# Rounding x and the first weights to posits in 16 bits, with a sticky last bit from ScalarE

## What was changed

The magnitude is no longer a float32 copy in the place of x: ScalarE takes the upper 16 bits of each x as a bf16 number and writes its absolute value to a bf16 tile of its own (three buffers). A third pass of ScalarE takes the sign (0 or 1) of the lower 16 bits, and VectorE sets the last bit of the clipped magnitude by an "or" with it, so that the rounding sees whether anything lay below. The large number, the sum and the difference are bf16, in place; the factor 2 of the magnitude and the factor 0.25 of conv 0's evacuation go, with other constants. The buffer of x is free once ScalarE has read it.

```diff
+        mag = sb("mag", [P, MBUFS, XMAX], BF16)
+        low = sb("low", [P, 2, XMAX], U16)
-        big = sb("big", [P, XMAX], F32)
+        big = sb("big", [P, XMAX], BF16)
-        rnd = sb("rnd", [P, XMAX], BF16)
...
+        def half_of(u, e):
+            src, n = unit(u)
+            return src.bitcast(U16).rearrange("p (n e) -> p n e", e=2)[:, 0:n, e]
...
-                    sp.wait_ge(rnd_ready, k - XBUFS + 2)
+                    sp.wait_ge(sticky_ready, k - XBUFS + 2)
+                    sp.wait_ge(sgn_ready, k - XBUFS + 2)
...
             def sign_and_magnitude(u):
                 src, n = unit(u)
+                if u >= MBUFS:
+                    act.wait_ge(q_ready, u - MBUFS + 1)
+                act.activation(mag[:, u % MBUFS, 0:n], half_of(u, 1).bitcast(BF16), ACT.Abs).then_inc(mag_ready, 1)
                 if u >= SBUFS:
                     act.wait_ge(q_ready, u - SBUFS + 1)
                 act.activation(sgn[:, u % SBUFS, 0:n], src[:, 0:n], ACT.Sign).then_inc(sgn_ready, 1)
-                act.activation(src[:, 0:n], src[:, 0:n], ACT.Abs, scale=2.0).then_inc(mag_ready, 1)
+                if u >= 2:
+                    act.wait_ge(odd_ready, u - 1)
+                act.activation(low[:, u % 2, 0:n], half_of(u, 0), ACT.Sign).then_inc(sticky_ready, 1)
...
             def front(u):
...
-                dve.tensor_scalar(m, m, 2.0 ** -11, 2.0 ** 13, ALU.max, ALU.min).then_inc(clipped, 1)
+                dve.tensor_scalar(m, m, LOWEST, HIGHEST, ALU.max, ALU.min).then_inc(clipped, 1)
                 dve.wait_ge(clipped, u + 1)
-                high = src.bitcast(U16).rearrange("p (n e) -> p n e", e=2)[:, 0:n, 1]
-                dve.tensor_scalar(exps[:, u % 2, 0:n], high, 0x7F80, None, ALU.bitwise_and).then_inc(exps_ready, 1)
+                dve.tensor_scalar(e, m.bitcast(U16), 0x7F80, None, ALU.bitwise_and).then_inc(exps_ready, 1)
+                dve.wait_ge(sticky_ready, u + 1)
+                dve.tensor_tensor(m.bitcast(U16), m.bitcast(U16), odd, ALU.bitwise_or).then_inc(odd_ready, 1)
 
             def back(u, dst, twice):
...
-                dve.tensor_scalar(f, f, 146.0 * 128, 150.0 * 128 + 96, ALU.add, ALU.min).then_inc(prec_ready, 1)
+                dve.tensor_scalar(f, f, FIRST_REGIME, NO_FRACTION, ALU.add, ALU.min).then_inc(prec_ready, 1)
                 dve.wait_ge(prec_ready, u + 1)
-                dve.scalar_tensor_tensor(g, f.bitcast(BF16), 1.0, e.bitcast(BF16), ALU.add, ALU.mult).then_inc(big_ready, 1)
+                dve.tensor_tensor(g, f.bitcast(BF16), e.bitcast(BF16), ALU.mult).then_inc(big_ready, 1)
                 dve.wait_ge(big_ready, u + 1)
+                dve.wait_ge(odd_ready, u + 1)
                 dve.tensor_tensor(m, m, g, ALU.add).then_inc(tot_ready, 1)
                 dve.wait_ge(tot_ready, u + 1)
-                dve.tensor_tensor(rnd[:, 0:n], m, g, ALU.subtract).then_inc(rnd_ready, 1)
+                dve.tensor_tensor(m, m, g, ALU.subtract).then_inc(rnd_ready, 1)
                 dve.wait_ge(rnd_ready, u + 1)
                 dve.wait_ge(sgn_ready, u + 1)
-                a, c = rnd[:, 0:n], sgn[:, u % SBUFS, 0:n]
+                a, c = m, sgn[:, u % SBUFS, 0:n]
```

More of the change, by code:

```diff
@@ L59 @@
 SBUFS = 3
+MBUFS = 3
+LOWEST, HIGHEST = 2.0 ** -12, 2.0 ** 12
+FIRST_REGIME, NO_FRACTION = 130.0 * 128, 134.0 * 128 + 31
 BIG, SMALL = BANDS * 2 * HALF, BANDS * 2 * QUAD
@@ L159, in build_program @@
         clipped = sem("clipped")
+        sticky_ready = sem("sticky_ready")
+        odd_ready = sem("odd_ready")
         exps_ready = sem("exps_ready")
@@ L450, in evacuate_aligned @@
                     act.wait_ge(read_out[2], c - 2)
-                act.activation(chunk_i(0, c), banks_by_row(0, c), ACT.Identity, bias=b[:, 0:1], scale=0.25
+                act.activation(chunk_i(0, c), banks_by_row(0, c), ACT.Identity, bias=b[:, 0:1], scale=1.0
                                ).then_inc(read_out[0], 1)
@@ L542, in front @@
                     return
-                src, n = unit(u)
-                m = src[:, 0:n]
+                n = unit(u)[1]
+                m, e, odd = mag[:, u % MBUFS, 0:n], exps[:, u % 2, 0:n], low[:, u % 2, 0:n]
                 dve.wait_ge(mag_ready, u + 1)
-                dve.tensor_scalar(m, m, 2.0 ** -11, 2.0 ** 13, ALU.max, ALU.min).then_inc(clipped, 1)
+                dve.tensor_scalar(m, m, LOWEST, HIGHEST, ALU.max, ALU.min).then_inc(clipped, 1)
                 dve.wait_ge(clipped, u + 1)
-                high = src.bitcast(U16).rearrange("p (n e) -> p n e", e=2)[:, 0:n, 1]
@@ L549, in front @@
-                dve.tensor_scalar(exps[:, u % 2, 0:n], high, 0x7F80, None, ALU.bitwise_and).then_inc(exps_ready, 1)
+                dve.tensor_scalar(e, m.bitcast(U16), 0x7F80, None, ALU.bitwise_and).then_inc(exps_ready, 1)
+                dve.wait_ge(sticky_ready, u + 1)
+                dve.tensor_tensor(m.bitcast(U16), m.bitcast(U16), odd, ALU.bitwise_or).then_inc(odd_ready, 1)
             def back(u, dst, twice):
-                src, n = unit(u)
-                m, e, f, g = src[:, 0:n], exps[:, u % 2, 0:n], dist[:, u % 2, 0:n], big[:, 0:n]
+                n = unit(u)[1]
@@ L554, in back @@
+                m, e, f, g = mag[:, u % MBUFS, 0:n], exps[:, u % 2, 0:n], dist[:, u % 2, 0:n], big[:, 0:n]
                 dve.wait_ge(dist_ready, u + 1)
-                dve.tensor_scalar(f, f, 146.0 * 128, 150.0 * 128 + 96, ALU.add, ALU.min).then_inc(prec_ready, 1)
+                dve.tensor_scalar(f, f, FIRST_REGIME, NO_FRACTION, ALU.add, ALU.min).then_inc(prec_ready, 1)
                 dve.wait_ge(prec_ready, u + 1)
-                dve.scalar_tensor_tensor(g, f.bitcast(BF16), 1.0, e.bitcast(BF16), ALU.add, ALU.mult).then_inc(big_ready, 1)
+                dve.tensor_tensor(g, f.bitcast(BF16), e.bitcast(BF16), ALU.mult).then_inc(big_ready, 1)
@@ L723, in _ @@
             steps = {1: 0, 3: 0}
-            pool.memset(middle[:], -63.75 * 128).then_inc(middle_ready, 1)
+            pool.memset(middle[:], -63.25 * 128).then_inc(middle_ready, 1)
             pool.iota(ramp[:], pattern=[[1, TABLE]], base=0, channel_multiplier=0).then_inc(ramp_ready, 1)
```

## The computation

```python
def posit_round(x, n, es):              # n = 8, es = 1
    sgn = jnp.sign(x)
    ax = jnp.clip(jnp.abs(x), minpos, maxpos)          # 2^-12 .. 2^12
    e_tot = jnp.floor(jnp.log2(ax))
    k = jnp.floor(e_tot / two_es)
    rlen = jnp.where(k >= 0, k + 2.0, -k + 1.0)
    fbits = jnp.maximum(n - 1.0 - rlen - es, 0.0)
    scale = jnp.exp2(e_tot)
    step = jnp.exp2(fbits)
    frac = jnp.round((ax / scale - 1.0) * step) / step
    q = jnp.clip((1.0 + frac) * scale, minpos, maxpos)
    return jnp.where(x == 0, jnp.zeros_like(x), sgn * q)
...
# x: (32, 16, 256, 256) float32; every convolution is 3x3, 16 to 16 channels, same size
x = conv(posit(x), posit(W0)) + b0
x = conv(relu(conv(x, w1) + b1), w2) + b2 + x      # layer 1
x = conv(relu(conv(x, w3) + b3), w4) + b4 + x      # layer 2
x = x + position_bias(rows, columns)               # layer 3, a small MLP of the distance
```

## Where the time went without the edit

| | us |
|---|---|
| device time, median of 3 (lowest, highest) | 490.77 (490.59, 491.47) |
| the profiled execution: span of its slowest core | 490.2 |
| spans of all eight cores in it | 487.2 to 490.2 |
| TensorE (PE) busy with matmuls | 429.8 |
| VectorE (DVE) busy | 326.9 |
| ScalarE (ACT) busy | 276.2 |
| GpSimd (POOL) busy | 89.8 |
| PE busy from 0 to 34.7 us | 3.2 |
| PE busy from 34.7 to 152 us (117.3 us) | 98.0 |
| PE busy from 152 to 353 us (201 us) | 197.1 |
| PE busy from 353 us to the end (137 us) | 131.4 |

### Profiler output for the unedited kernel

One profiled execution on the slowest core, in us unless ns is written; L12 is line 12 of the kernel. 1 busy time (PEld: TensorE's weight loads), 2 busy tenths in 40 slices (PEclk: granted clock), 3 DMA queues, 4 the chain that ended last, 5 costly groups with the idle time before them and its releaser, 6 DMA issues.

```text
span 490.2 us, 16716 instructions; the slowest of 8 cores (487.2 to 490.2 us)
## 1 busy us (share of the span) xinstructions
PE 429.8 (88%) x7624; PEld 164.1 (33%) x7624; DVE 326.9 (67%) x479; ACT 276.2 (56%) x434; POOL 89.8 (18%) x154
## 2 busy tenths in 40 slices
PE   0027589697999999999999999999999999999995
PEld 0002123232334433333343333343334333334451
DVE  3999939599649687686959494949686632233414
ACT  5664685869057492929485656658483626153530
POOL 0001424311160202122120115010411111021010
PEclk9999789898989999999999999999999999999998
DMA  7422211100320505050505022231402020202014
GB/s 187 165 86 88 88 44 46 44 3 1 70 106 22 156 3 174 3 173 3 174 4 147 30 66 109 51 127 40 115 3 87 3 88 3 87 3 88 35 56 172
DMA packets 15622, 36.16 MB, mean 74 GB/s; under 512 B 2240, under 2 KB 3008, under 8 KB 15552
## 3 DMA queue, kind: packets, MB, share of 16 engines
q1 hardware_dynamic: 15552, 35.10, 22.8%
HBM read 18.31 MB, written 16.78 MB: 72 GB/s over the span
## 4 chain that ended last, share of the span: by engine, by line
PE 61%; DVE 25%; issue 6%; ACT 6%; DMA 1%; POOL 1%; ACTq 0%; SPq 0%; DVEq 0%; POOLq 0%
PE psum L316 35%; PE psum L334 24%; DVE t L609 6%; DVE big L558 4%; DVE rnd L562 4%; DVE x_in L560 4%; DVE x_in L546 2%; ACT sgn L417 2%; ACT x_in L418 2%; PE psum L297 2%; DVE exps L549 1%; DVE dist L556 1%; DMA x_in<-in_x 1%; ACT t L463 1%; ACT t L451 1%
## 5 line engine op out<-in xcount | busy, mean ns | idle before, releaser
L316 PE MATMUL psum<-t,w 64*64 64x512 f32 (+1 forms) x2112 | 235.8, 591 | 1.8 <-DVE t L609 1.8
L334 PE MATMUL psum<-t,w 32*32 32x512 f32 (+2 forms) x4224 | 158.1, 615 | 21.5 <-ACT t L451 5.7
L463 ACT ACTIVATE t<-psum,b 128x2048 f32<-128x2048 f32 (+35 forms) x50 | 53.2, 1098 | 156.3 <-PE psum L316 84.5
L316 PEld LDWEIGHTS psum<-t,w 64*64 64x64 f32 x2112 | 77.2, 134 | 157.9 <-issue 150.0
L334 PEld LDWEIGHTS psum<-t,w 32*32 32x32 f32 x4224 | 67.8, 105 | 98.4 <-issue 68.1
L695 POOL TENSOR_SCALAR t<-t,cst 128x4 f32<-128x4 f32 (+2 forms) x100 | 46.9, 497 | 285.6 <-ACT t L463 219.5
L483 ACT ACTIVATE hid<-logs,ml,norm 128x64 f32<-128x64 f32 (+31 forms) x256 | 89.7, 447 | 5.7 <-PE psum L316 5.7
L625 DVE SCALAR_TENSOR_TENSOR o<-psum,b_out,t 128x256 f32<-128x256 f32 (+31 forms) x126 | 51.3, 479 | 29.1 <-PE psum L316 16.8
L609 DVE SCALAR_TENSOR_TENSOR t<-psum,b,t 128x512 f32<-128x512 f32 x64 | 43.6, 743 | 28.4 <-PE psum L334 14.6
L599 DVE TENSOR_SCALAR t<-psum,b 128x1024 f32<-128x1024 f32 (+17 forms) x25 | 22.2, 913 | 50.3 <-PE psum L316 27.9
L546 DVE TENSOR_SCALAR x_in<-x_in 128x1032 f32<-128x1032 f32 (+1 forms) x34 | 23.2, 683 | 39.3 <-ACT x_in L418 39.3
(11 more groups left out here) (41 smaller groups left out, 108.1 us busy)
## 6 DMA issues: line engine op xcount, KB each, us to landing
out<-o SPq DMA_DIRECT2D x64, 256.0 KB, 3.4
x_in<-in_x SPq DMA_DIRECT2D x28, 516.0 KB, 5.4
x_in<-in_x SPq DMA_DIRECT2D x6, 387.0 KB, 6.9
w<-in_w SPq DMA_DIRECT2D x4, 192.0 KB, 6.9
raw<-in_w SPq DMA_DIRECT2D x1, 192.0 KB, 2.5
cst<-in_const SPq DMA_DIRECT2D x1, 130.5 KB, 5.6
scl<-in_scalars SPq DMA_DIRECT2D x1, 1.5 KB, 5.6
ml<-in_mlp SPq DMA_DIRECT2D x1, 1.5 KB, 5.6
```

The source lines that it names most:

```text
L316: mm = pe.matmul(put[HALF * z:HALF * (z + 1), 2 * band + p, lo:lo + n], big_w[lanes, band, dx], cols(src, lanes, 2 * band + z), start=begi ...
L334: mm = pe.matmul(put[at:at + QUAD, 2 * band + p, lo:lo + n], small_w[lanes, band, dx], cols(src, lanes, 2 * band + z), start=begin and dx ...
L463: a = act.activation(t[l][:, slots, PITCH + at:PITCH + at + m], banks(l, i)[:, slots, off:off + m], ACT.Relu, bias=b[:, l:l + 1])
```

## Timing with the edit

New time over old: 0.9641, so faster.

The changed kernel takes 473.57 us (473.36 to 473.82, 4 runs) against 491.03 us before: the ratio is 0.9641, 95% interval 0.9628 to 0.9655, so 17.5 us were won, where 10.4 had been forecast. The profiled execution spans 472.0 us on its slowest core.

What follows compares the result with a forecast made beforehand. TensorE, nearly full after the first 150 us, bounds the kernel, so only its idle time there can be won: 4.1 - 1 + 2.5 + 0.8 + 4.0 = 10.4 us, giving 480.4 us, range 475 to 486.

Steps and rivals of the forecast that it cites:

- The start: Before the first convolution, where TensorE waits 20.1 us for the first rounded x: 4.1 us sooner (4.9 less 0.8).
- VectorE's passes over four halves and the weights: Before the first convolution: four smaller halves and the weights, about 1.1 and 0.5 us less each, 4.9 us won.
- ScalarE's third pass: Before the first convolution: it comes before the "or" and before the distance, giving back 0.8 us.
- The waits after the start: Once the convolutions run: 2.5, 0.8 and 4.0 us won, 1 us lost.
- 2.5 us wait for an evacuation: TensorE's wait for a VectorE evacuation behind two rounding halves: it comes 2.9 us earlier, removing the 2.5 us.
- an exponent that is ready sooner: After the start: an exponent ready sooner wins some 0.8 us.
- 4.0 us of waits for residual sums: TensorE's waits of 2.2 + 1.8 us for residual sums standing behind the rounding in VectorE's order: all go.
- the extra ScalarE pass: While the pipeline fills: another ScalarE pass of about 1.0 us stands ahead of an evacuation, 1 us lost.
- The step that failed: Over the whole kernel: only TensorE's waits were summed, each at its own length, with no term for matmul time.
- The rival that the prediction named: Extra ScalarE pass delays evacuations 1 us in each of 13 rounds, residual sums no earlier: about 500 us; slower 0.06.

## Looking back

### Why the prediction was right in direction and too small

**The main cause.** The kernel became 17.5 us faster because VectorE's rounding of a half job became shorter, from 6.3 to about 4.9 us, with the three wide passes (the large number, its addition and its subtraction) at 0.70 in place of 1.24 us. That is shown: with about 1.4 us of VectorE time per half job given back and everything else of the change kept, the kernel took 495.1 us (one execution) in place of 473.6, and every wait of TensorE for VectorE returned. Given back in the first 14 of 35 units alone it took 484.1 us, so the start and the filling of the pipeline account for about half of what VectorE's time is worth and the full rounds for the other half.

**The start.** The forecast was 4.1 us sooner: 4.9 us from VectorE's passes over four halves and the weights, less 0.8 us for ScalarE's third pass. The first convolution began at 27.1 in place of 31.6 us on the slowest cores, 4.5 us sooner (4.6 as a mean of the eight): right. Both parts fit as well: with VectorE's time given back it began 5.2 and 5.6 us later in two runs, and without ScalarE's pass 0.8 us sooner.

**The waits after the start.** The prediction removed the 2.5 us wait for an evacuation that stood behind two rounding halves, 0.8 us for an exponent that is ready sooner, and the 4.0 us of waits for residual sums, and lost 1 us to the extra ScalarE pass: 6.3 us. TensorE's idle time after its start shrank by 6.4 us (10.9 in all, with the 4.5 of the start): right in sum, and each wait moved that way. The 2.5 us and the 4.0 us are gone, the waits for ScalarE's half of conv 3's evacuations went from 4.2 to 3.2 us, and the wait for conv 0's second evacuation grew from 5.7 to 6.6 us. That the waits for residual sums go with VectorE's length is shown: at the old length, with the extra ScalarE pass, TensorE waited 9.3 us for them.

**ScalarE's extra pass.** Priced at 0.8 us at the start and 1 us in the filling; without the pass the kernel takes 2.7 us less, 0.8 of them at the start. So it costs half as much again as forecast, and the miss lies behind the start.

**The step that failed.** The forecast took TensorE's matmuls as they were and added up waits alone, so it put the change in matmul time at nothing. The same 7624 matmuls took 422.7 in place of 429.8 us on the slowest core, 7.1 us less (428.5 and 422.3 us as means of the eight cores, 6.2 less), and 10.9 + 7.1 is the whole 18.0 us between the two traces. Nearly all of the 7.1 us lie in the filling: from 54 to 152 us the granted clock was 0.87 to 0.91 before, and the same work ran at 0.91 and then at 1.00 after. That the clock was low there could be read from the trace before the change; it was not priced. The step that failed is therefore the silent one, that a wait costs its own length.

**What that term is made of.** A wait of TensorE can be followed by matmuls at a lower clock. With one wait of 2.9 us put back into the changed kernel, at the place where one had gone, the granted clock of the 12 us around it fell from 1.00 to 0.86, TensorE's busy time rose by 1.7 us, and the kernel became 4.75 us slower. The stretch that holds this place, from the end of the wait for conv 3's first evacuation to the work behind its second, took 27.8 us before and 21.8 after: 6.0 us won where 2.5 had been forecast, 2.8 of them idle time and 3.2 busy time. The run explains the idle time and about half of the 3.2 us.

**What stays open.** The other half follows the wait for conv 3's first evacuation, and here the traces differ from core to core. At 3.8 us, in the kernel before, this wait was followed by slower matmuls on all eight cores. At 3.2 us it was so on four of eight cores in the changed kernel, and on 21 of 40 cores in all the profiles with a wait of that length. The four cores with the slow matmuls were busy for only 0.2 us longer over the whole kernel than the four without, so what is spared at one wait is spent elsewhere. What decides it is not shown. With VectorE's time given back in the first 14 units alone, 2.7 us of waits and 1.5 us of busy time came back in that stretch on the slowest core, but only 0.7 us of busy time in all.

Another 2.4 us of the 7.1 come from a granted clock of 0.81 at about 136 to 150 us in the kernel before, which follows no wait. No such stretch shows in the six other profiled executions, one of them of the kernel before with a single evacuation moved. The mean granted clock of the eight cores was 0.976 in this execution and 0.980 to 0.984 in nineteen others of the same kernel, whose slowest core spanned 489.0 us as a median and not 490.2. So this part looks like chance and not like the change: about 1 us of the 18 belongs to that one execution, and the matmul time that the change saved is nearer 5 us than 7, an estimate from these numbers.

**The rival that the prediction named**, an extra pass that delays an evacuation in each round and a residual sum that comes no sooner, did not come about. A part of it is real, though: with VectorE at its old length the kernel with the extra pass is about 4 us slower than before, and TensorE waits 9.3 us for residual sums in place of 4.0. How much of that is the pass and how much the rest of the change was not tried.

### What to carry to other kernels

Before summing up waits, read the granted clock of each stretch: where it is below 1.00 behind a wait, some matmul time can go with the wait, here 1.7 us with one of 2.9 us. Compare it over several cores and executions before it is priced, as one trace can hold a slow stretch that the others do not. A pass added on an engine with room still costs where it stands ahead of an evacuation in that engine's program order, here 2.7 us, so the time that it saves elsewhere must stand ahead of a longer wait. Where two engines hold halves of one evacuation behind the same producer, a shorter producer helps and a new order need not: moving one half forward took away a 2.5 us wait for one engine and made the waits for the other 3.2 us longer.

### What the runs showed of the hardware

ScalarE's pass takes as long over 16 bits as over 32: 1055 ns for every second 16-bit value, 1053 ns for float32. VectorE's one-operand pass over the same 1032 columns went from 709 ns in float32 to 437 to 543 ns in 16 bits. Sixteen bits alone did not do it: the exponent pass took 703 ns while it read every second 16-bit value of x, and 437 ns once it read the packed tile (L569 above). The two passes in the kernel before:

```profile
L546 DVE TENSOR_SCALAR x_in<-x_in 128x1032 f32<-128x1032 f32 x28 | 19.9, 709 | 32.7 <-ACT x_in L418 32.7
L549 DVE TENSOR_SCALAR exps<-x_in 128x1032 uint16<-128x1032 uint16 x28 | 19.7, 703 | 1.0
```

In the profiled execution of the kernel before, the granted clock fell to 0.81, neither of its two levels of 1.2 and 2.4 GHz, on all eight cores at about 134 to 137 us, while TensorE was busy throughout. It stayed there for 4 to 5 us on one die (cores 0 to 3) and for some 15 us on the other. Core 0 (die 0) and core 4 (die 1), columns as above:

```profile
core 0: us, PE busy (x) PEld busy (x) DVE busy (x) ACT busy (x) POOL busy (x), PEclk, DMA share, GB/s
140.00:144.00 4.00, 4.00 (x48) 1.39 (x40) 0.62 (x1) 3.49 (x4) 3.15 (x7) 0.94 0.01 4
144.00:148.00 4.00, 4.00 (x123) 2.17 (x128) 3.00 (x5) 4.00 (x5) 1.06 (x1) 1.00 0.03 6
```

```profile
core 4: us, PE busy (x) PEld busy (x) DVE busy (x) ACT busy (x) POOL busy (x), PEclk, DMA share, GB/s
140.00:144.00 4.00, 4.00 (x82) 1.63 (x66) 1.41 (x2) 2.90 (x3) 1.78 (x6) 0.81 0.02 4
144.00:148.00 4.00, 4.00 (x68) 1.29 (x76) 1.70 (x3) 4.00 (x5) 2.43 (x3) 0.81 0.00 0
```

The Trainium skill (TensorE: Matmul & The Clock Gate, "Seeing it yourself") names a peak-current limiter that takes a whole die to 13/16 of its clock, and says that it holds while the load lasts. The level agrees with the 0.81 here. The duration does not: on the slowest core the clock was back at 1.00 from 152 us on, with TensorE busy for 197 of the next 201 us. Nor was it always a whole die: cores 2 and 3 alone were at 0.81 again for about 4 us each at 190, 243 and 348 us, and cores 0 and 1 of the same die were not.
